# One product of two columns for the sums of |x| of two pairs, one search for their factors, and x scaled three periods ahead

**Profile.** One profiled execution on the slowest core, in us unless ns is written; L12 is line 12 of the kernel. 1 busy time (PEld: TensorE's weight loads), 2 busy tenths in 40 slices (PEclk: granted clock), 3 DMA queues, 4 the chain that ended last, 5 costly groups with the idle time before them and its releaser, 6 DMA issues.

```text
span 538.9 us, 9850 instructions
## 1 busy us (share of the span) xinstructions
PE 532.2 (99%) x2384; PEld 351.7 (65%) x2384; DVE 443.3 (82%) x636; ACT 454.1 (84%) x706; POOL 414.7 (77%) x259
## 2 busy tenths in 40 slices
PE   8999999999999999999999999999999999999996
PEld 4787766666666666666666666666666666666663
DVE  7898678888888888888888888888888888888865
ACT  5998779888888988988988988988988988987864
POOL 2456878887887887887887887887887887889883
PEclk9999999999999999999999999999999999999998
DMA  8937878877878877878878878888889888985754
GB/s 226 228 79 198 185 189 215 200 182 201 202 179 201 192 186 206 191 183 210 186 185 213 182 185 217 176 186 223 171 187 222 171 189 222 207 234 110 206 115 187
DMA packets 57312, 102.75 MB, mean 191 GB/s; under 512 B 6449, under 2 KB 40498, under 8 KB 57298
## 3 DMA queue, kind: packets, MB, share of 16 engines
q1 hardware_dynamic: 47762, 70.34, 43.0%
q0 software_dynamic: 8640, 31.46, 35.7%
q10 hardware_dynamic: 896, 0.79, 0.5%
HBM read 69.01 MB, written 33.55 MB: 190 GB/s over the span
## 4 chain that ended last, share of the span: by engine, by line
PE 97%; DMA 1%; SPq 1%; issue 0%; DVEq 0%; DVE 0%; ACT 0%
PE g_ps L755 39%; PE g_ps L762 36%; PE o_ps L836 11%; PE g_ps L742 10%; DMA xq<-in_x_dram 1%; PE g_ps L783 1%; PE g_ps L862 0%; SPq L255 0%; SPq L242 0%; DVEq L119 0%; PE g_ps L773 0%; DVE xt L623 0%; ACT xt_hi L465 0%; SPq L257 0%; DVE wq_words L691 0%
## 5 line engine op out<-in xcount | busy, mean ns | idle before, releaser
L755 PE MATMUL g_ps<-w,xt_hi 128*128 128x512 f32 x896 | 237.4, 407 | 0.0
L616 DVE TENSOR_TENSOR gg<-g_ps,gg 64x512 fp32r<-64x512 f32 x252 | 173.6, 689 | 69.7 <-ACT gg L454 63.5
L762 PE MATMUL g_ps<-w,lo 128*128 128x512 f16 x896 | 204.6, 379 | 0.0
L454 ACT ACTIVATE gg<-g_ps 64x512 fp32r<-64x512 f32 x252 | 148.4, 589 | 59.3 <-PE g_ps L755 52.6
L755 PEld LDWEIGHTS g_ps<-w,xt_hi 128*128 128x128 f32 x896 | 168.5, 188 | 42.6
L337 POOL TENSOR_TENSOR res<-res,bias_bc 128x1024 f32<-128x1024 f32 x60 | 130.3, 2172 | 48.8 <-DVE res L645 48.8
L645 DVE TENSOR_TENSOR res<-o_ps,low 64x1024 f32<-64x1024 f32 x120 | 146.7, 1223 | 9.0 <-ACT low L475 5.3
L762 PEld LDWEIGHTS g_ps<-w,lo 128*128 128x128 f16 x896 | 79.1, 98 | 102.0 <-issue 15.8
L328 POOL TENSOR_TENSOR lo<-xt,xt_hi 128x1024 f16<-128x1024 f32 x56 | 143.4, 2561 | 0.4 <-ACT xt_hi L421 0.4
L475 ACT ACTIVATE low<-o_ps 64x1024 f32<-64x1024 f32 x124 | 125.4, 1011 | 2.0 <-PE o_ps L836 0.4
L341 POOL DMA_DIRECT2D res<-in_x_dram x60 | 53.4, 890 | 44.6 <-POOL res L337 37.5
(11 more groups left out here) (64 smaller groups left out, 184.7 us busy)
## 6 DMA issues: line engine op xcount, KB each, us to landing
xq<-in_x_dram SPq DMA_DIRECT2D x252, 128.0 KB, 3.4
out_dram<-res SPq DMA_DIRECT2D x62, 512.0 KB, 3.1
res<-in_x_dram POOLq DMA_DIRECT2D x60, 512.0 KB, 5.6
wq_words<-in_x_dram SPq DMA_DIRECT2D x2, 512.0 KB, 7.5
res<-in_x_dram SPq DMA_DIRECT2D x2, 512.0 KB, 4.5
out_dram<-wq_words SPq DMA_DIRECT2D x3, 256.0 KB, 2.0
xq<-in_x_dram ACTq DMA_DIRECT2D x4, 128.0 KB, 3.7
wq_words<-in_L_ffn_w_q_dram SPq DMA_DIRECT2D x4, 128.0 KB, 4.4
```

What stands on the lines that cost most here:

```text
L454: nc.scalar.activation(gg[two][b][rows(b), cols(h)], g_ps[two][h][rows(b), :], ACT.Copy).then_inc(s_ghi, 1)
L616: nc.vector.tensor_tensor(gg[two][b][rows(1 - b), cols(h)], g_ps[two][h][rows(b), :], gg[two][b][rows(b), cols(h)].bitcast(fp32), ALU.subtract
L755: last = nc.tensor.matmul(g_ps[two][h][:, :], xt_hi[two][:, k, :], w[:, k, cols(h)], start=(first and k == 0), stop=(not first and k == KT ...
L762: last = nc.tensor.matmul(g_ps[two][h][:, :], lo16[two][:, k, :], w16[:, k, cols(h)], start=(first and k == 0), stop=(not first and k == K ...
```

**Old kernel.**

- measured time, median of 3: 540.68 us (540.67 to 540.72)
- profiled execution, its own time: 540.59 us
- its span: 538.9 us
- granted clock of TensorE, mean: 0.997
- PE busy: 532.2 us, 99% of the span
- ACT busy: 454.1 us, 84%
- DVE busy: 443.3 us, 82%
- POOL busy: 414.7 us, 77%
- chain that ended last: PE 97%, DMA 1%, all else 1% or less each
- products of the sums (L773): 56, with a median record of 167 ns each

**Reference program.**

```python
# x: (128, 64, 1024) float32; itok: (128,) in 0..15; cond weights: (16, 64, 64) float32
# w_q: (1024, 1024) int8; scale: (1024,) float16; bias: (1024,) float16
W = cond_weights[itok]                       # one 64 x 64 matrix for each batch
y = einsum('bct,bcd->bdt', x, W)
w = w_q.astype(float16) * scale[None, :]
z = einsum('bsi,io->bso', y, w) + bias
out = x + z
```

**Modification.** Only odd pairs n now do the work of the factors, and they do it for the two pairs n + 3 and n + 4 at once: one product with two columns of sums, one clamp and two exponent operations on two columns. The sums, factors and inverses of the four slots lie in one tile each, side by side. The ScalarE sums of |x| stay one for each pair. `scale_x` runs in the period of pair n for pair n + 3, and no longer for n + 4: in an even n ahead of the transfer that adds x, in an odd n behind it, after a wait for the factors. TensorE waits for the clamp only in even periods. `couples` counts the searches done.

```diff
         return exists(pair) and (pair >= F16 if isinstance(pair, int) else True)
+    def couples(s, r, ahead):
+
+
+        return TWO * r + (s + ahead - F16) // TWO + 1
+
     def plain(pair):
         return isinstance(pair, int) and PLAIN <= pair < PAIRS
...
         lo16 = [sb(f"lo16_{s}", [P, KT, P], fp16) for s in range(TWO)]
         ones = sb("ones", [P, P], bf16)
         size = sb("size", [P, O], bf16)
-        sums = [sb(f"sums{s}", [P, 1], bf16) for s in range(SLOTS)]
-        clamped = sb("clamped", [P, 1], fp32)
-        factor = [sb(f"factor{s}", [P, 1], fp32) for s in range(SLOTS)]
-        inverse = [sb(f"inverse{s}", [P, 1], fp32) for s in range(SLOTS)]
+        sums = sb("sums", [P, SLOTS], bf16)
+        clamped = sb("clamped", [P, TWO], fp32)
+        factor = sb("factor", [P, SLOTS], fp32)
+        inverse = sb("inverse", [P, SLOTS], fp32)
         both = [sb(f"both{s}", [P, O], fp32) for s in range(TWO)]
         res = [sb(f"res{s}", [P, O], fp32) for s in range(SLOTS)]
...
                 nc.gpsimd.dma_start(res[t][:, :], pair_of(x_pairs, pair), accum_op=ALU.add).then_inc(s_xadd[t], DMA)
             def scale_x(s):
-                nc.gpsimd.tensor_scalar(xq[s][:, :, :], xq[s][:, :, :], factor[s][:, 0:1], 1.0, ALU.mult, ALU.mult
+                nc.gpsimd.tensor_scalar(xq[s][:, :, :], xq[s][:, :, :], factor[:, s:s + 1], 1.0, ALU.mult, ALU.mult
                                         ).then_inc(s_xs, 1)
             def add_both(pair):
...
                     add_both(pair - 2)
                 else:
                     bias_on_sum(pair - 2, (s - 2) % SLOTS)
-                    if scaled(pair + 4):
-                        pool.wait_ge(s_factor, TWO * (pair + 4 - F16 + 1))
+                    if scaled(pair + 3) and not s % TWO:
+
+                        scale_x((s + 3) % SLOTS)
+                    if scaled(pair + 3) and s % TWO:
+                        pool.wait_ge(s_factor, TWO * couples(s, r, 3))
                     x_on_sum(pair - 2, (s - 2) % SLOTS)
-                    if scaled(pair + 4):
-                        scale_x(s)
+                    if scaled(pair + 3) and s % TWO:
+                        scale_x((s + 3) % SLOTS)
                 if isinstance(pair, int) and pair in (EARLY_X + 1, EARLY_X + 3):
                     add_bias(LAST - 1 if pair == EARLY_X + 1 else LAST)
                 if plain(pair - 1) and pair - 1 not in end_x:
...
                 return [act.value_load(cond_sb[0:1, bass.ds(pair * BP + b, 1)], min_val=0, max_val=S - 1)
                         for b in range(BP)]
-            def pick_scaled(pair, s, numbers):
-
-                act.wait_ge(s_factor, TWO * (pair - F16 + 1))
+            def pick_scaled(pair, s, r, numbers):
+
+                act.wait_ge(s_factor, TWO * couples(s, r, 0))
                 for b, c in enumerate(numbers):
                     nc.scalar.activation(cw[s % TWO][b][:, :],
                                          parts[:, bass.ds(c, 1), b * D:(b + 2) * D].bitcast(fp32)
-                                         .rearrange("p a d -> p (a d)"), ACT.Copy, scale=inverse[s][:, 0:1]
+                                         .rearrange("p a d -> p (a d)"), ACT.Copy, scale=inverse[:, s:s + 1]
                                          ).then_inc(s_cw, 1)
             def sum_size(pair, s, r):
...
                 act.wait_ge(s_xq[s], DMA * NQ * (r + 1))
                 with nc.allow_low_precision(reason="only the exponent of the sum is used, with room above it"):
                     nc.scalar.activation(size[:, :], xq[s][:, :, :].rearrange("p q t -> p (q t)"), ACT.Abs,
-                                         accum_out=sums[s][:, 0:1]).then_inc(s_size, 1)
+                                         accum_out=sums[:, s:s + 1]).then_inc(s_size, 1)
             def pick(pair, two):
...
             def end_pick():
                 act.wait_ge(s_end_zero, 2)
-                act.wait_ge(s_factor, TWO * (LAST - F16 + 1))
+                act.wait_ge(s_factor, PAIRS - F16)
                 for b in range(BP):
                     c = act.value_load(cond_sb[0:1, LAST * BP + b:LAST * BP + b + 1], min_val=0, max_val=S - 1)
                     for n in range(2):
                         nc.scalar.activation(end_w[n][rows(b), rows(b)],
                                              parts[rows(b), bass.ds(c, 1), n * D:(n + 1) * D].bitcast(fp32)
                                              .rearrange("p a d -> p (a d)"), ACT.Copy,
-                                             scale=inverse[LAST % SLOTS][rows(b), 0:1]).then_inc(s_end_w, 1)
+                                             scale=inverse[rows(b), LAST % SLOTS:LAST % SLOTS + 1]).then_inc(s_end_w, 1)
             def end_turn():
...
                 act.wait_ge(s_o, BP * (pair - 1))
                 if scaled(pair):
                     take_down(pair - 2)
-                    pick_scaled(pair, s, numbers)
+                    pick_scaled(pair, s, r, numbers)
                     g_high(pair, s % TWO, 0)
                 else:
                     g_high(pair, s % TWO, 0)
...
             dve.wait_ge(s_one, 1)
             nc.vector.memset(one_row[0:1, :], 1.0).then_inc(s_one, 1)
-            def find_factor(pair, s, bank):
-
-                dve.wait_ge(s_sum, pair - F16 + 1)
-                nc.vector.tensor_scalar(clamped[:, 0:1], bank[:, 0:1], SUM_RANGE[0], SUM_RANGE[1], ALU.max, ALU.min
+            def find_factors(s, r, bank):
+
+                c = slice(s % SLOTS, s % SLOTS + TWO)
+                dve.wait_ge(s_sum, couples(s, r, 0))
+                nc.vector.tensor_scalar(clamped[:, :], bank[:, 0:TWO], SUM_RANGE[0], SUM_RANGE[1], ALU.max, ALU.min
                                         ).then_inc(s_clamped, 1)
-                dve.wait_ge(s_clamped, pair - F16 + 1)
-                nc.vector.tensor_scalar(inverse[s][:, 0:1].bitcast(int32), clamped[:, 0:1].bitcast(int32),
+                dve.wait_ge(s_clamped, couples(s, r, 0))
+                nc.vector.tensor_scalar(inverse[:, c].bitcast(int32), clamped[:, :].bitcast(int32),
                                         EXPONENT, None, ALU.bitwise_and).then_inc(s_factor, 1)
-                nc.vector.tensor_scalar(factor[s][:, 0:1].bitcast(int32), clamped[:, 0:1].bitcast(int32),
+                nc.vector.tensor_scalar(factor[:, c].bitcast(int32), clamped[:, :].bitcast(int32),
                                         EXPONENT, EXPONENT, ALU.bitwise_and, ALU.bitwise_xor).then_inc(s_factor, 1)
             def transpose(pair, s, r, two):
...
                     g_low(pair, s % TWO, 0)
                     if not scaled(pair + 1):
                         add_up(pair - 1, (s - 1) % SLOTS, r + (s - 1) // SLOTS)
-                if scaled(pair + 4):
+                if s % TWO and scaled(pair + 3) and exists(pair + 4):
                     if scaled(pair):
                         dve.wait_ge(s_cw, BP * (pair + 1))
-                    find_factor(pair + 4, s, g_ps[(s + 1) % TWO][1])
+                    find_factors(s + 3, r, g_ps[(s + 1) % TWO][1])
             rounds(dve, period, 1)
...
                 pe.wait_ge(s_ghi, GP * (pair + 1))
                 pe.wait_ge(s_glo, GP * (pair + 1))
-            def spread_size(pair, s, bank):
-                pe.wait_ge(s_size, pair - F16 + 1)
-                nc.tensor.matmul(bank[:, 0:1], ones[:, :], sums[s][:, 0:1], start=True, stop=True).then_inc(s_sum, 1)
+            def spread_sizes(pair, s, bank):
+
+                pe.wait_ge(s_size, pair + 1 - F16 + 1)
+                nc.tensor.matmul(bank[:, 0:TWO], ones[:, :], sums[:, s:s + TWO], start=True, stop=True
+                                 ).then_inc(s_sum, 1)
             def keep_warm(count):
                 for _ in range(count):
...
                     two = s % TWO
                     high(two, 0, True)
                     low16(two, 0, False)
-                    if exists(pair + 4):
+                    if s % TWO and exists(pair + 4):
                         split_done(pair - 1)
-                        spread_size(pair + 4, s, g_ps[(s + 1) % TWO][1])
-                    pe.wait_ge(s_clamped, pair - F16 + 4 if exists(pair + 3) else PAIRS - F16)
+                        spread_sizes(pair + 3, (s + 3) % SLOTS, g_ps[(s + 1) % TWO][1])
+                    if not s % TWO and exists(pair + 3):
+                        pe.wait_ge(s_clamped, couples(s, r, 2))
                     if isinstance(pair, int) and pair == LAST:
                         low16(two, 1, True, range(END_S3))
...
                     stage3(pair - 1, (s - 1) % TWO)
                     return
                 stage2(s % TWO, 0)
-                if scaled(pair + 4):
-                    if pair + 4 == F16:
+                if s % TWO and scaled(pair + 3):
+                    if pair + 3 == F16:
                         pe.wait_ge(s_ones, 1)
                     split_done(pair - 1)
-                    spread_size(pair + 4, s, g_ps[(s + 1) % TWO][1])
```

(5 more changed lines are left out.)

**Outcome.** About level: a run takes 0.31% less time than it did.

The changed kernel takes 539.16 us (median of 9 runs, 538.86 to 539.41), the kernel before 540.67 us (median of 9, 540.38 to 541.46). The ratio is 0.9969, with a 95% interval of 0.996 to 0.9978. That is 1.51 us less, inside the predicted range of 538.9 to 540.2 us and a little beyond the likeliest value of 539.4 us.

What follows compares the result with a forecast made beforehand. TensorE was taken to bound the kernel; 0.4 to 0.65 us from products in the fp16 periods plus 0.6 us at pairs 4 and 6 gave 1.0 to 1.3 us saved, likeliest 539.4 us, range 538.9 to 540.2 us.

Steps and rivals of the forecast that it cites:

- TensorE bounds the kernel: Whole kernel: TensorE is busy 99% of the span; only its own sequence or a new wait of it can move the end.
- A product in the loop: Loop: each dropped product of sums saves 0.015 to 0.025 us; the 26 in fp16 periods give 0.4 to 0.65 us.
- A product of two columns: Products of sums that stay: a second column should cost nothing that can be seen.
- The two products dropped in the opening: Opening, pairs 4 and 6: dropping the product of sums saves 0.3 us each, 0.6 us in all.
- The transpose: Odd periods: it needs the later scaling's result and slips by about 0.65 us, expected to be absorbed before reaching TensorE.
- The slower ending: Slip reaches TensorE as 0.1 us in each of some 27 odd-even couples: 2.7 us more, about 542.2 us; chance slower 0.06.
- The three DVE operations that went from every second period: DVE, every second period: three small operations removed, off the chain.
- the later issue of the transfer that adds x: Even periods: the transfer is issued about a microsecond later, which nothing waits for soon.

**Why the prediction was right in its time, and wrong in one term.**

The main cause of the shorter time is that TensorE, the engine that sets the end, issues 28 products of the sums fewer. The changed kernel took 539.16 us against 540.67 us. With one product put back into every even period, and nothing else undone, it took 540.11 us. A second run of the unaltered change took 539.14 us. So putting the products back undoes 0.95 us of the 1.51 us. Of this, 0.67 us are in the loop, where 50 periods took 406.67 us before, 406.00 us after, and 406.67 us again with the product back.

The cause of the other 0.56 us is open. The kernel before with only the scaling moved took 540.23 us, 0.42 us less than the 540.65 us of before beside it. The changed kernel with three idle DVE operations put back into each even period took 539.65 us, 0.49 us more than without. With the 0.95 us that makes 1.86 us, more than the whole gain, so the three differences overlap or one of them is partly chance, and they can't be added up.

- TensorE bounds the kernel, and only its own sequence or a new wait of it can count. This held: its share of the chain is 97% before and after. With the three idle DVE operations put back the loop stayed at 406.00 us.
- A product in the loop was put at 0.015 to 0.025 us, 0.4 to 0.65 us in all. It measured 0.027 us each, 0.67 us over 25 of them. The mechanism was right and the size slightly low. The record of such a product lasts 167 ns and that of its weight load 98 ns; whoever had priced it by its record would have forecast over 4 us.
- A product of two columns costs what one of one column does. This held: the periods that keep one still last 8.13 us.
- The two products dropped in the opening, at pairs 4 and 6, were put at 0.3 us each, 0.6 us in all. This term was wrong by about half. The stretch of pair 4 took 6.89 us before, 6.77 us with the product back and 6.52 us in the changed kernel, so 0.25 to 0.37 us there. The stretch of pair 6 took 8.52 us with the product back and 8.47 us without, so 0.05 us. That is 0.3 to 0.4 us for both. The long distance around the product at pair 4 (0.60 us between the starts of its neighbours, against 0.23 us without a product) held a wait: the split that the product has to wait for had ended only at 44.92 us, and its weight load started at 45.14 us. At pair 6 such a wait was in the kernel before too (8.71 us, with the split ended at 62.22 us and 0.48 us around the product). With the product put back into the changed kernel the split there had ended at 61.36 us, and the product cost 0.05 us. So the forecast booked a wait as the price of a product.
- The opening nevertheless gained 0.94 us in the profiles, counted from pair 1. What I left out is that TensorE's waits for the split of the pair before got shorter at pairs 6 and 7. The kernel before with only the scaling moved has an opening 0.59 us shorter, and the interval of its ratio to before is 0.9984 to 1.0002. In its profile ScalarE paused 0.34 us ahead of its second pick (its copy of a chosen matrix) of pair 6, where before it paused 1.07 us. Whether the move does that or chance does stays open, and so does most of the 0.49 us of the idle DVE operations: at most 0.17 us of it shows in the profiles. That the time came out so near the likeliest value was luck in part. The two errors ran against each other: 0.6 us was forecast for the opening on too high a price of its products, and 0.94 us came, partly from elsewhere. Without that part, the products' own 0.95 us would have given about 539.7 us, still in the range, but less of a gain than the likeliest case.
- The transpose was to slip by about 0.65 us every second period and be absorbed. It slips by 0.68 us in the loop, and DVE waits 19.0 us in all for it, and nothing of it arrives: with the slip alone, on the kernel before, the loop took 406.67 us as it had without. A slipped transpose ended at 241.24 us, and ScalarE took its high part at 246.62 us, behind a split that waits for TensorE. The slower ending by way of this slip did not come. The three DVE operations that went from every second period, and the later issue of the transfer that adds x, were put at nothing. In the loop neither shows: with the operations put back it stays at 406.00 us, and with the scaling moved at 406.67 us.

**What to carry to other kernels.**

Price a small product on a saturated TensorE by the distance between its neighbours' starts, in a stretch with it and one without; its own record overstates it by a factor of six here. Do so separately for a steady loop and for an opening where the same product also waits for a late partner: a distance that holds a wait is not a price, and does not carry over to the next pair. A later producer off the critical engine cost DVE 19 us of waiting in all here and the loop nothing, since the result was used only 5 us later, at a time that the bounding engine sets.

**What the hardware showed that I had not expected.**

The first surprise is that five products of 128 rows by one column, each with a weight load of 98 ns of its own, cost TensorE 0.025 us each between products of 512 columns. The weight loads were not what counted; the loader was busy only 65% of the span, so it had room, though that this is the reason was not tried by itself. The Trainium skill, TensorE: Matmul & The Clock Gate, section Back-to-back issue gap, gives about 60 cycles at 2.4 GHz, an issue floor of 25 ns, as the isolated gap of a product of 1 to 64 columns. It adds that in a stream with weight loads the isolated gap counts too little for products of few columns. The traces agree with the 25 ns, and here it did not count too little: 2.49 us for 100 products with a weight load each, at a mean granted clock of 0.999.

The second is an operation of DVE that became four times as long by taking two columns in place of one. Writing the inverse took 154 ns for one column in the kernel before, and 623 ns on average (up to 2.04 us) for two, so that halving their number raised DVE's busy time. With the same work as two operations of one column they took 149 ns each. The timelines of DVE and of GpSimd in the changed kernel show that the long one ends with GpSimd's addition of the bias, which runs from 251.28 to 253.43 us. The first row is from the opening, where GpSimd was idle, and there an operation on two columns took 0.17 us:

```profile
60.13 0.17 DVE L609 TENSOR_SCALAR inverse<-clamped 128x2 int32<-128x2 int32 x1
...
251.28 2.15 POOL L342 TENSOR_TENSOR res<-res,bias_bc 128x1024 f32<-128x1024 f32 x1 [1.02 <-DVE res L654]
...
252.68 0.16 DVE L606 TENSOR_SCALAR clamped<-g_ps 128x2 f32<-128x2 f32 x1
252.87 0.59 DVE L609 TENSOR_SCALAR inverse<-clamped 128x2 int32<-128x2 int32 x1
...
253.38 0.15 DVE L611 TENSOR_SCALAR factor<-clamped 128x2 int32<-128x2 int32 x1
```

The clamp, which also has two columns but reads them from PSUM, was not held up (0.16 us), nor was the second exponent operation, which starts as GpSimd ends. The Trainium skill, VectorE: DVE Perf Modes, section Mode 2×_2P, says that an operation with a single tensor source can read it through both read ports when source and destination lie in SBUF and their outermost dimension of more than one element is even, or odd and equal in both. The Trainium skill, GPSIMD Engine Reference, section Key points, says that GpSimd shares its SBUF interfaces with VectorE and contends with operations in such a mode. The traces agree with both: two columns in SBUF were held, two columns from PSUM were not, and a single column, which leaves no such dimension, was never held (156 ns at most). Which mode an operation ran in is not in the profile. It cost no time here, since DVE had the room: 539.05 us with operations of one column, 539.14 us with two.
